# Building the first group's operands on the matrix engine in a fused attention and mixture-of-experts layer

**Profiler page.** One profiled execution on the slowest core, in us unless ns is written; L12 is line 12 of the kernel. 1 busy time (PEld: TensorE's weight loads), 2 busy tenths in 40 slices (PEclk: granted clock), 3 DMA queues, 4 the chain that ended last, 5 costly groups with the idle time before them and its releaser, 6 DMA issues.

```text
span 481.1 us, 8795 instructions
## 1 busy us (share of the span) xinstructions
PE 421.5 (88%) x2996; PEld 261.3 (54%) x2996; DVE 364.0 (76%) x626; ACT 284.0 (59%) x537; POOL 187.5 (39%) x312
## 2 busy tenths in 40 slices
PE   2966738699999999999999999898979888999995
PEld 2732414344544455454554445447858666788883
DVE  5874845868988988898888955427887797987873
ACT  5623535056877768786877778635537544565552
POOL 3020004403635546323314043305565455575663
PEclk9997756659999999999999999779999999999998
DMA  7715260000101001010100000016111201631310
GB/s 228 258 44 172 66 195 0 3 1 3 52 3 52 1 14 41 4 52 2 53 1 4 1 5 2 1 39 110 53 44 46 66 22 43 113 80 54 86 22 22
DMA packets 17378, 24.76 MB, mean 51 GB/s; under 512 B 2474, under 2 KB 7466, under 8 KB 17338
## 3 DMA queue, kind: packets, MB, share of 16 engines
q1 hardware_dynamic: 16890, 23.92, 18.5%
q0 software_dynamic: 320, 0.20, 0.2%
q10 hardware_dynamic: 128, 0.13, 0.1%
HBM read 18.73 MB, written 5.05 MB: 49 GB/s over the span
## 4 chain that ended last, share of the span: by engine, by line
PE 59%; DVE 20%; issue 9%; DMA 4%; ACT 4%; SPq 3%; ACTq 1%; POOL 0%; DVEq 0%; POOLq 0%
PE o_bank L1246 14%; PE tb L1229 12%; PE sp L1190 10%; DVE mx L902 7%; PE tb L1358 4%; PE sp L1358 4%; DVE sw L1068 3%; PE o_bank L1336 3%; PE sp L1195 2%; DMA wbc<-g_scr 2%; ACT pt L732 2%; PE sp L1209 1%; PE o_bank L1339 1%; DVE gg L1075 1%; ACTq L625 1%
## 5 line engine op out<-in xcount | busy, mean ns | idle before, releaser
L902 DVE TENSOR_REDUCE mx<-sp 128x2 f32<-128x1024 f32 (+3 forms) x192 | 175.6, 955 | 39.4 <-PE sp L1195 30.0
L732 ACT ACTIVATE pt<-tb 128x512 f32<-128x512 f32 (+2 forms) x320 | 157.1, 556 | 75.1 <-PE tb L1229 74.2
L573 POOL TENSOR_TENSOR gl<-gg,gh 128x512 fp32r<-128x512 f32 x64 | 88.1, 1377 | 65.6 <-ACT gh L768 63.7
L1190 PE MATMUL sp<-k_stk,q_stk 62*128 62x512 f32 (+3 forms) x384 | 88.7, 442 | 14.6 <-DVE mx L902 7.3
L1229 PE MATMUL tb<-q_stk,k_stk 64*128 64x512 f32 (+3 forms) x384 | 90.7, 426 | 12.1 <-ACT pt L732 11.8
L551 POOL TENSOR_TENSOR tick<-tick 128x1 f32<-128x1 f32 x96 | 18.8, 196 | 191.1 <-ACT pt L732 190.4
L1246 PE MATMUL o_bank<-pt,v_all 128*32 128x512 f32 (+3 forms) x768 | 80.6, 515 | 0.0
L1068 DVE TENSOR_TENSOR sw<-silu,wbc 128x512 f32<-128x512 f32 x64 | 56.2, 878 | 28.3 <-ACT silu L779 16.9
L1190 PEld LDWEIGHTS sp<-k_stk,q_stk 62*128 62x128 f32 x384 | 42.9, 200 | 61.3 <-DVE mx L902 43.0
L1229 PEld LDWEIGHTS tb<-q_stk,k_stk 64*128 64x128 f32 x384 | 47.5, 200 | 40.0 <-ACT pt L732 24.4
L768 ACT CAST gh<-gg 128x512 fp32r<-128x512 f32 x64 | 39.6, 618 | 39.4 <-DVE gg L1075 38.4
(11 more groups left out here) (176 smaller groups left out, 511.8 us busy)
## 6 DMA issues: line engine op xcount, KB each, us to landing
wbc<-g_scr SPq DMA_DIRECT2D x32, 256.0 KB, 3.3
q_stk<-q_scr SPq DMA_DIRECT2D x28, 96.0 KB
w13r<-w_t SPq DMA_DIRECT2D x1, 2048.0 KB, 10.5
q_scr<-q_hi SPq DMA_DIRECT2D x8, 256.0 KB, 3.3
k_stk<-k_scr SPq DMA_DIRECT2D x14, 96.0 KB
x<-x_in SPq DMA_DIRECT2D x4, 256.0 KB, 3.8
q_scr<-q_lo SPq DMA_DIRECT2D x4, 256.0 KB, 3.5
result<-x SPq DMA_DIRECT2D x4, 256.0 KB, 2.3
```

Of the source, the lines that this page charges most:

```text
L573: pool.tensor_tensor(gl[m % 4][:, :], gg[m % 2][:, :], gh[m % 4][:, :].bitcast(F), ALU.subtract).then_inc(d_lo, 1)
L732: act.activation(pt[:, p0:p0 + 2 * len(heads) - 1:2, 0:w], src, ACT.Exp).then_inc(e_done, 1)
L902: dve.reduce_max(dst, src[:, :, 0:keys_of(i, c)], AX.X).then_inc(s_free, 1)
L1190: last = pe.matmul(dst[:, k, 0:w], q_stk[n % NQ][rows_[k], i // TC, t, P * (i % TC):P * (i % TC + 1)], k_stk[n % NQ][rows_[k], C2 * c:C2 * ...
```

**Starting point.**

| | us |
|---|---|
| median of 3 runs | 484.88 (483.14 to 485.05) |
| the profiled execution | 483.04 |
| its span, first to last instruction | 481.1 |
| PE busy in the span | 421.5 (88%) |
| DVE busy | 364.0 (76%) |
| ACT busy | 284.0 (59%) |
| POOL busy | 187.5 (39%) |

**Task.**

```
x = x + linear_attention(layernorm(x))      # (h q^T) h^T h, no softmax
y = layernorm(x)
h = rmsnorm(y); q, k, v = h @ wqkv          # 16 heads of 8, 4 key/value heads
q, k = rope(q), rope(k)
y = y + softmax(causal(q k^T / sqrt 8)) v @ wo
h = rmsnorm(y)                              # 8 experts, top 2
x = x + y + sum_e gate_e * (silu(h w1_e) * (h w3_e)) @ w2_e
```

**Change tried.** Four things are done.

1. Group 0's stacks are no longer filled by DMA. POOL builds eight 128x128 matrices of zeros and ones (`sel`, in the memory that `gate_rows` uses much later). PE multiplies `q_hi`, `q_lo`, `k_hi` and `k_lo` by them, which puts each row where the stack wants it, into PSUM (`place`); ACT (5 times) and DVE (once) copy the PSUM tiles to the stacks. For `k_stk` ACT adds a column of ones in the rows that need it (`one_rows`, two small DVE sums). `pads(0)`, `first_queries` and all DMAs of lines 426, 433, 518 and 625 go.
2. Batch 1's tiles move in memory so that `pt` lies over batch 0's tiles and the tables only. ACT's first exponential waits for DVE's last low part and for batch 0's scratch writes. A 1-column exponential is put ahead of the wait.
3. The experts' weights are rounded in 12 pieces of 128x512 inside periods 0 to 3, after the p pairs named in `WEIGHTS_AT`; `aside` moves one period later.
4. Groups 1 and 2 are loaded on POOL's queue, and SP keeps the writes.

The diff, cut to its core:

```diff
+        s_sel = ExitStack()
+        sel = sb("sel", [P, 8, P], FR, s_sel)
+        s_sel.close()
...
         s_b = ExitStack()
         pt = sb("pt", [P, NPB, C2], F, s_b)
         s_b.close()
+        s_a.close()
...
             write_k(0)
-            sp.wait_ge(pad, 2)
-            sp.wait_ge(a_lo, 2)
-            for h in range(REP):
-                sp.dma_start(q_stk[0][RW * (h % 2) + 2 * HD:RW * (h % 2) + NROW, 0, h // 2, :].bitcast(F),
-                             q_lo[0][HD * h:HD * (h + 1), 0:C2].bitcast(F)).then_inc(ld_q0, 16)
+            write_q(0, 0)
             write_q(0, 1)
-            write_q(0, 0)
...
-            for n in (1, 2):
-                sp.wait_ge(pad, 2 * (n + 1))
-                load_k(n)
-                load_q(n)
             load_m(0, 0)
             write_k(1)
...
+            pool.memset(sel[:, :, :].bitcast(F), 0.0).then_inc(pl_z, 1)
+            pool.wait_ge(pl_z, 1)
+            def place(part, t, src):
+                blk = sel[:, part, :].rearrange("p (r n) -> p r n", r=2)[:, :, HD * t:HD * (t + 1)]
+                pool.tensor_copy(blk, src).then_inc(pl_z, 1)
...
             pool.memset(v_all[:, :, :, HD + 1:32], 0.0).then_inc(cst, 1)
...
+            pool.wait_ge(scr_k[0], K_DONE)
+            pool.wait_ge(scr_q[0], Q_DONE)
+            for n in (1, 2):
+                pool.wait_ge(pad, 2 * n)
+                load_keys(pool, n, ld_first[n - 1])
+                load_queries(pool, n, ld_first[n - 1])
...
-                    if s == TC and n < 4:
-                        aside(n)
+                    if s == TC and 0 < n < 5:
+                        aside(n - 1)
...
-            first_queries()
+            act.wait_ge(on, 2)
+            place_k(0)
+            place_k(1)
+            place_q(0, 0)
             high_part(2)
             copy_v(0)
             copy_t2(1)
+            place_q(1, 0)
+            place_q(1, 1)
             pads(1)
...
-            act.wait_ge(ld_moe, 32)
-            act.copy(w2h[:, :, :, :], w2r[:, :, :, :]).then_inc(w_hi, 1)
-            for i in range(2):
-                e0, e1 = i * E // 2, (i + 1) * E // 2
-                act.copy(w13h[:, e0:e1, :], w13r[:, e0:e1, :]).then_inc(w_hi, 1)
-            for sem_, count in ((scr_k[1], K_DONE), (scr_q[1], Q_DONE)):
-                act.wait_ge(sem_, count)
+            act.activation(tick[:, 0:1], m_half[:, 0:1], ACT.Exp)
+            act.wait_ge(a_lo, 3 * B)
+            act.wait_ge(scr_k[0], K_DONE)
+            act.wait_ge(scr_q[0], Q_DONE)
...
+                        if n < 4 and (s, part) in WEIGHTS_AT:
+                            weights(n, WEIGHTS_AT.index((s, part)))
...
+            def place(bank, hi, lo, part, rows_):
+                pe.matmul(bank, sel[0:rows_, part, :], hi, start=True, stop=False)
+                pe.matmul(bank, sel[0:rows_, part + 1, :], lo, start=False, stop=True).then_inc(pl, 1)
+            def place_q(c):
+                pe.wait_ge(a_lo, 2 + c)
+                cs = slice(C2 * c, C2 * (c + 1))
+                for j in range(2):
+                    if j == 0 or c:
+                        pe.wait_ge(pl_act, 1 + j + 2 * c)
+                    else:
+                        pe.wait_ge(pl_act, 2)
+                    if j and c:
+                        pe.wait_ge(pl_dve, 1)
+                    place(XA[1][j], q_hi[0][:, cs], q_lo[0][:, cs], 2 * j, P)
...
+            for c in range(NC_):
+                place(XA[1][c], k_hi[0][:, :], k_lo[0][:, :], 4 + 2 * c, 64)
             turn_again(1)
+            place_q(0)
...
                 if k == 2:
+                    place_q(1)
                     project_k(1)
```

More of the change, by code:

```diff
@@ L213, in build_program @@
         s_a = ExitStack()
[L214 to L229, removed]
+        h_a, ht_a, g_sb, m_sb, q_hi, q_lo, k_hi, k_lo = ([None] * B for _ in range(8))
+        s_a0 = ExitStack()
+        for b in (1, 0):
+            scope = s_a if b else s_a0
+            h_a[b] = y[:, T * b:T * (b + 1), :]
+            ht_a[b] = otok[:, TC * b:TC * (b + 1), :, :].rearrange("p t g d -> p (t g d)")
+            g_sb[b] = sb(f"g_sb{b}", [P, HID], F, scope)
+            m_sb[b] = sb(f"m_sb{b}", [P, HID], F, scope)
+            q_hi[b] = sb(f"q_hi{b}", [P, S], FR, scope)
+            q_lo[b] = sb(f"q_lo{b}", [P, S], FR, scope)
+            k_hi[b] = sb(f"k_hi{b}", [64, C2], FR, scope)
+            k_lo[b] = sb(f"k_lo{b}", [64, C2], FR, scope)
+        cq, sq = sb("cq", [P, S], F, s_a0), sb("sq", [P, S], F, s_a0)
+        ck, sk = sb("ck", [64, C2], F, s_a0), sb("sk", [64, C2], F, s_a0)
+        t_cos = [sb(f"t_cos{i}", [P, C2], F, s_a0) for i in range(2)]
+        t_sin = sb("t_sin", [P, C2], F, s_a0)
+        s_a0.close()
         s_b = ExitStack()
@@ L351, in stage_c, with load_keys, load_queries @@
                     f(b, BANKS_C[b])
+        def load_keys(queue, n, done):
+            for half in range(2):
+                queue.dma_start(k_stk[n % NQ][RW * half:RW * half + NROW, :].bitcast(F),
+                                k_scr[:, HD * n:HD * (n + 1), :]).then_inc(done, 16)
+        def load_queries(queue, n, done):
+            for h in range(REP):
+                r0 = RW * (h % 2)
+                queue.dma_start(q_stk[n % NQ][r0:r0 + NROW, :, h // 2, :].bitcast(F),
+                                q_scr[REP * n + h].rearrange("t d (c n) -> (t d) c n", c=NC_)
+                                ).then_inc(done, 16)
         @block.sync
@@ L617, in high_part, with place_k, place_q @@
                     act.copy(q_hi[b][:, C2 * (i - 1):C2 * i], t_cos[n % 2][:, :]).then_inc(a_hi, 1)
[L619 to L626 removed]
+            def place_k(c):
+                act.wait_ge(pl, c + 1)
+                act.activation(k_stk[0][:, C2 * c:C2 * (c + 1)], XA[1][c], ACT.Identity,
+                               bias=one_rows[:, 0:1]).then_inc(pl_act, 1)
+            def place_q(c, j):
+                act.wait_ge(pl, 3 + 2 * c + j)
+                act.copy(q_stk[0][:, c, j, :], XA[1][j]).then_inc(pl_act, 1)
             def copy_v(b):
```

89 lines of the change are left out of this document (43 added, 46 removed).

**Effect.** Faster: a run takes 2.5% less time than it did.

The changed kernel takes 471.72 us (median of 4 runs, 470.06 to 473.01), the kernel before beside it 484.01 (482.62 to 485.05): ratio 0.9746, interval 0.9703 to 0.9789. A second set of runs gave a ratio of 0.975 (0.9711 to 0.9789). Four of them took 470.10 to 474.71 us; two more, at 477.93 and 478.41 with a mean granted clock of 0.93, count as slow runs and are left out. The eight that are left from both sets have a median of 471.9. The forecast of 475.0 lies 3.3 above the first median. The total came out right, but three of its terms did not: the first scores brought about 2 us less than was said, the move of `pt` and the casts nearly 2 us more each. These partly cancelled, so that the total came as close as it did is in part luck.

What follows compares the result with a forecast made beforehand. PE was taken to bound it from 108 us on, two long waits to stand out in the head. -0.9 + 3.5 + 8.1 - 2.1 = 8.6 us off 483.04 gives 474.4; forecast 475, own range 471 to 478.5, wider range 467.5 to 481.5.

Steps and rivals of the forecast that it cites:

- New constants: POOL's added memset and twelve copies make PE's first matmul late: loss 0.9 us, bounds 0.2 to 2.6.
- First scores: Head: placing by PE instead of DMA starts scores earlier and runs `project_k(1)` at full clock; gain 3.5 us, bounds 2.4 to 4.1.
- DVE sets the pace ... and carries the gain along: Behind `project_k(1)`, DVE's scores and rotations carry the 3.5 us gain on to the upper scores at 59.16.
- no wait over 2 us on PE: Sign expected in the profile: PE waits at most 2 us between the first score and the upper scores' end.
- `pt` off batch 1's tiles: First exponential no longer waits for batch 1's scratch writes, removing PE's wait until 74.02; gain 8.1 us, bounds 7 to 8.5.
- Casts in the periods: Twelve casts of 0.62 in ACT's slack cost 0.7 us a period in three periods: loss 2.1, bounds 0 to 7.4.
- the 0.35: PE's delay at its second p matmul after slot 4: a 0.62 cast less ACT's 0.25 gap; the same after slot 8.
- POOL's loads: Twelve DMA issues for groups 1 and 2 on POOL, 7.7 to 12.8 us, fit before its first mask: taken as nothing.
- The clock did not come back early: Rival: less idle keeps period 0 at 2.4 GHz, worth 4.7 us and about 1 more: 469; chance 0.20.
- Casts whole: Rival: each cast in periods 0 to 3 costs its 0.62, 7.4 us instead of 2.1: 480; chance 0.15.
- POOL blocked: Rival: twelve slow issues on POOL, 3.3 us each, make the masks 16 us late: 491; chance 0.06.
- the wait renamed: Rival: something else, as the transfer of maxima, holds the first exponential: 483; chance 0.04.

Runs made afterwards that it cites:

- sel_late: Changed kernel with the 0/1 matrices built on POOL only after DVE's `y`, and the pads of `v_all` first; 473.51 us.
- t0_first: Changed kernel with the transpose of maxima ahead of batch 1's first query projection and the last placing pair not waiting for ACT's other copy; 472.6 us.
- changed_again: The changed kernel itself, unaltered, run and profiled a second time; median 472.7 us, ratio's interval 0.9711 to 0.9789.
- pt_alone: Kernel before with only `pt` moved off batch 1's tiles and the small table-loading exponential put ahead of the wait; 475.83 us.
- pt_and_casts: Kernel before with `pt` moved, the small exponential, the weight casts moved into periods 0 to 3 and `aside` a period later; 476.02 us.
- casts_in_head: Changed kernel with the three large weight casts back in the head, ahead of the table load; 476.2 us.
- loads_on_sp: Changed kernel with the loads of groups 1 and 2 back on SP's queue; 475.85 us.

**Why the prediction was right, point by point.**

The sum was -0.9 + 3.5 + 8.1 - 2.1 = 8.6 us. By the two profiles it is 0.45 up to the upper scores (59.16 to 58.71), 9.85 from there to the transpose (29.06 to 19.21), 0.10 in period 0, and -0.3 from there to the last copy of `o_sb` (320.99 to 310.87: 10.12 of 10.40 left); the end moved by 9.8.

*New constants, -0.9: size right, cause wrong.* The copies took 1.71/12 = 0.14 each, the lower of my two bounds, and the constants ended at 8.95, ahead of PE's 9.74. PE waited for `y`, whose four instructions doubled beside POOL's memset of 7.60 to 8.95: the longest took 1644 ns from 7.38 and so ended at 9.02, just behind the memset. That PE's first matmul came at the 9.7 I had named was luck. I had priced POOL's work as a queue ahead of PE and not looked at what DVE does meanwhile. The Trainium skill had the rule (SBUF — State Buffer, "Who interferes with whom": a `tensor_scalar` can hold the port pair that GpSimd needs); 1.11 against 2.22, and 1.11 again in sel_late, agree with a contention.

*First scores, +3.5: right at the place, not carried along.* The first score came at 37.44 (36.4 said): PE was slower in its first stretch (four transposes at 13.29 took 1.06, 0.60 before; why is open, since the granted clock reads 1.00 from 12 to 16 in both), and PE waited 1.05 for ACT's copy of the values. `project_k(1)` ran at full clock, 1.91 us, as assumed, but began at 40.12, where 38.2 + 0.9 = 39.1 was said. That its last placing pair waits for ACT's fourth copy was read rightly (0.68 at 39.45), but that copy waited in turn for the pair that stands behind the first scores (0.31, at 38.82) and ended at 39.40 instead of 37.7 + 0.9 = 38.6. Net of the constants its end gained 1.64 instead of 2.6. The failing step is "DVE sets the pace ... and carries the gain along". Behind `project_k(1)` DVE stands for PE once more, for the transpose of maxima, and the projection of queries is ahead of that on PE. The clock fell, 0.72 on the mean of 44 to 50, just as the projection ran: it took 3.37 at 46.47, before 1.98 at 47.89. So DVE stood 1.2 us longer (first before, then now):

```profile
50.43 0.28 DVE L924 COPY m_rows<-sp 32x128 f32<-32x128 f32 x1 [0.45 <-PE sp L1203]
```

```profile
49.99 0.28 DVE L944 COPY m_rows<-sp 32x128 f32<-32x128 f32 x1 [1.66 <-PE sp L1248]
```

From there DVE did carry along what was left, 0.44 here and 0.45 at the upper scores. In t0_first, with the order turned, it stood 0.55 and the upper scores came 0.9 earlier; but two executions of one kernel differ by more in that stretch (changed_again), so neither 0.45 nor 0.9 is a firm number. The sign "no wait over 2 us on PE" failed at 59.99, where PE, early at the upper scores, stood 4.00 for DVE's maxima.

*`pt` off batch 1's tiles, +8.1: right, and too small for this pair.* The wait went, nothing took its place, and PE, dense at 0.50 up to 69.3, then DVE (busy 2.80 of 2.90 us from 75 to 77.9) set what was left. The way from upper scores to transpose shortened by 7.7 to 9.9 in the nine kernels with the new place of `pt` and no additions, and pt_alone gained 8.2 in its median. The 9.85 of the two profiles lies above my bound of 8.5. Of the 1.73 over the wait's 8.12, 0.59 goes with the move of `aside`, which I had put at nothing. Before, `aside` ran on POOL beside DVE's last steps ahead of the transpose, and the first of these took more than twice as long as now (before, then now). PE's wait for them fell from 1.94 to 1.35.

```profile
86.90 0.40 DVE L906 TENSOR_TENSOR mx<-mx 128x16 f32<-128x16 f32 x1
```

```profile
77.18 0.17 DVE L926 TENSOR_TENSOR mx<-mx 128x16 f32<-128x16 f32 x1
```

(Between pt_alone and pt_and_casts, where `aside` moved too, that wait fell from 1.65 to 1.34.) Another 0.65 is that the first eight products with values took 1.28 at 69.29 and 1.93 at 78.16 before; in changed_again they took 1.93 too. The remaining 0.5 is not told apart. That the casts had to leave the head is not shown: casts_in_head lost nothing there that stands out of the scatter.

*Casts in the periods, -2.1: mis-sized.* They took 0.62 each as read, but periods 1 to 3 grew by only 0.1 each, 0.3 in all. After slot 4 ACT has no gap from the cast at 118.85 to the last of the six exponentials, as I said, but the p matmul that I made 0.35 late comes 11.31 after its period's transpose (121.26 - 109.95), and came 11.32 after it before (131.67 - 120.35). The delay had gone on ACT already: the exponential behind the cast came 0.15 later in its period (119.36 - 109.95 = 9.41 against 129.61 - 120.35 = 9.26), and the six began at 10.84 in both (120.79 and 131.19). The step that failed is the 0.35, which took one gap of 0.25 as all that ACT could give; that PE stood in step with ACT was read from a start time, not from a wait.

*POOL's loads, 0: right.* 0.57 to 0.72 an issue, for keys as for queries with twice the pieces, done at 59.33 with the first mask at 65.18. DVE was busy beside them for 3.97 of the 4 us from 44 to 48, with reductions. The 3100 ns of the Trainium skill (SBUF — State Buffer, "A bandwidth-pool intuition that's wrong (but worth ruling out)") did not appear; the exception for reductions in its section "Who interferes with whom" agrees.

*The rivals.* The clock did not come back early: 0.50 from 77.9 to 97, as forecast; its 4.7 was the price of something that did not happen, and the added matmuls put that price at 0.8 to 4.7. Casts whole (7.4) is excluded by 0.1 a period, POOL blocked by its rows, the wait renamed by ACT's 64.00.

*What remains open.* Medians of the edits lie within 6 us while runs of one kernel spread over up to 6.5 (casts_in_head, 471.36 to 477.86). Why the changed kernel takes some 4 us less than pt_alone (471.9 against 475.83), when its own marks in the head gain only 0.45, was not separated: no kernel has the placing alone, the two stood in different sets, and the mean granted clock differs as well (0.927 to 0.936 in pt_alone's runs, 0.941 to 0.954 in the changed kernel's).

**What to carry to other kernels.**

Price the memory that a tile shares: a single wait of 8 us for scratch writes to be read out was worth two thirds of a four-part change, and moving addresses, with the wait that hangs on them, removed it. A small instruction put on an engine with slack is not priced by the delay where it stands but by how late that engine still is where another waits for it, here 0.1 instead of 0.7 us a period; and work put on an idle engine is priced by what its neighbours do in that moment. Before reading a gain of 2 us out of two profiles, profile the same kernel twice.

**What the runs showed of the hardware.**

DVE's four 128x128 `tensor_scalar` took 1.11 us alone and 2.22 beside a POOL memset of 1.35 us, the longest of them ending 0.07 us behind it. Twelve DMA issues on POOL took 0.57 to 0.72 us each beside DVE's reductions and operations on two tensors.

In the changed kernel the granted clock fell to 0.50 behind a stretch with gaps (75 to 77.9 us, PE busy 1.04 of 2.90) and stayed there to 97 though PE was busy 17.07 of 19.10 us. It rose near the first products with values (at 69.29 and 94.15); PE had no gap just before either (3.30 of 3.30 us busy at 66 to 69.3, 3.00 of 3.00 at 93 to 96). With 25 and 30 added matmuls the clock stood at 1.00 from 78 to 81 and period 0 was 0.5 to 0.8 us shorter, with 19 it fell there and period 0 was 6 us longer; no median was lower for it. Runs of one program differed by up to 6.5 us, and in loads_on_sp their time goes with their mean granted clock (472.73 us at 0.951, 478.0 at 0.931).
